# Last stage of a fused four-stage kernel: state kept for all blocks, another finishing order, outputs split between two engines

**Profiler page.** The page is one execution under the profiler, slowest core; times in us unless marked ns, Lnnn a source line. Parts: engine busy times, 40 slices in busy tenths (PEclk is TensorE's granted clock), DMA queues, the critical chain, the costliest instruction groups (busy, mean ns, idle before and its releaser), DMA issues.

```text
span 305.2 us, 6539 instructions
## 1 busy us (share of the span) xinstructions
PE 224.0 (73%) x1522; PEld 189.8 (62%) x1522; DVE 167.0 (55%) x671; ACT 125.8 (41%) x386; POOL 132.7 (43%) x210
## 2 busy tenths in 40 slices
PE   2675299897984538899999999984578676899300
PEld 1143274386962524799999999733577565799300
DVE  4964576379358972355555555411035666577920
ACT  2322144454415061466666666400255444476100
POOL 4677734002450366545555551077536752010270
PEclk9965555557995558999999999998659889799855
DMA  1211299633433111236545455431234443241010
GB/s 20 42 42 56 80 311 342 173 80 82 82 82 111 51 19 34 65 92 117 116 103 107 101 112 88 128 113 53 79 100 116 120 112 101 86 122 51 18 47 0
DMA packets 34024, 28.63 MB, mean 94 GB/s; under 512 B 7122, under 2 KB 26620, under 8 KB 33988
## 3 DMA queue, kind: packets, MB, share of 16 engines
q1 hardware_dynamic: 28420, 17.53, 23.3%
q0 software_dynamic: 2976, 5.97, 8.0%
q10 hardware_dynamic: 2592, 4.72, 5.4%
HBM read 23.54 MB, written 5.05 MB: 94 GB/s over the span
## 4 chain that ended last, share of the span: by engine, by line
PE 52%; DVE 14%; issue 11%; POOL 11%; ACTq 3%; ACT 2%; DMA 2%; another core or an unknown queue 1%; POOLq 0%; SPq 0%; DVEq 0%
PE bank L1013 17%; PE bank L1033 11%; PE bank L1080 7%; POOL big L488 5%; PE bank L905 3%; ACTq L802 2%; POOL ohp L569 2%; PE bank L946 2%; PE bank L1009 1%; PE bank L949 1%; PE bank L1077 1%; POOL out_dram L608 1%; DVE big L1461 1%; PE bank L867 1%
## 5 line engine op out<-in xcount | busy, mean ns | idle before, releaser
L588 POOL DMA_INDIRECT hg<-h_rows,map x39 | 37.1, 950 | 36.1 <-PE bank L1009 30.4
L1013 PE MATMUL bank<-hgT,ws 128*128 128x128 f32 x312 | 41.3, 275 | 0.9 <-DVE hgT L1389 0.9
L1033 PE MATMUL bank<-w,hid 128*128 x312 | 41.6, 276 | 0.3 <-issue 0.2
L601 POOL DMA_INDIRECT big<-expert_rows,sloti x32 | 30.9, 966 | 22.5 <-DMA expert_rows<-es 13.5
L1013 PEld LDWEIGHTS bank<-hgT,ws 128*128 128x128 f32 x312 | 37.9, 192 | 1.1 <-DVE hgT L1389 1.1
L1033 PEld LDWEIGHTS bank<-w,hid 128*128 128x128 f32 x312 | 38.0, 192 | 0.8 <-issue 0.6
L743 ACT ACTIVATE hid<-bank,bh 128x128 f32<-128x128 f32 x78 | 24.4, 364 | 32.2 <-PE bank L1013 19.7
L792 ACT ACTIVATE hid<-bank,bh 128x128 f32<-128x128 f32 x88 | 25.2, 370 | 25.0 <-PE bank L1013 10.5
L1397 DVE TENSOR_SCALAR hid<-bank,bh 128x128 f32<-128x128 f32 x78 | 23.8, 346 | 21.1 <-PE bank L1013 16.3
L1080 PE MATMUL bank<-wo,hid 128*128 x176 | 27.5, 307 | 8.0 <-issue 4.3
L1013 PE MATMUL bank<-big,ws 128*128 x176 | 28.1, 309 | 3.9 <-issue 1.9
(11 more groups left out here) (331 smaller groups left out, 389.9 us busy)
## 6 DMA issues: line engine op xcount, KB each, us to landing
ws<-in_L_cond_Wi_dram ACTq DMA_DIRECT2D x18, 256.0 KB
b2blk<-in_L_cond_exp_b_dram SPq DMA_DIRECT2D x39, 64.0 KB
expert_rows<-es SPq DMA_DIRECT2D x39, 64.0 KB
w<-in_L_cond_exp_w_dram SPq DMA_DIRECT2D x1, 2048.0 KB, 16.0
gb<-in_L_cond_gamma_dram SPq DMA_DIRECT2D x22, 64.0 KB, 2.7
gb<-in_L_cond_beta_dram SPq DMA_DIRECT2D x22, 64.0 KB, 3.0
h_rows<-big SPq DMA_DIRECT2D x4, 256.0 KB, 2.3
ws<-in_L_cond_Wi_dram SPq DMA_DIRECT2D x4, 256.0 KB
```

The source lines that it names most:

```text
L588: pool.indirect_dma_start(out=hg[:, b % RING, :], out_offset=None, in_=hdram, in_offset=bass.IndirectOffsetOnAxis(ap=map1[:, b:b + 1], axi ...
L601: pool.indirect_dma_start(out=yg[:, i, k, :], out_offset=None, in_=edram, in_offset=bass.IndirectOffsetOnAxis(ap=sloti[:, i, k:k + 1], axi ...
L1013: last = mm(ps[2 + 2 * (c // 2) + u][:, c % 2 * P:(c % 2 + 1) * P], ws[:, w, c * P:(c + 1) * P], rows, start=True, stop=True)
L1033: last = mm(ps[6 + u][:, 0:D], hid[:, u, c, :], w2[:, bass.ds(e, 1), c, :], start=(c == 0), stop=(c == FC - 1))
```

**Old kernel.**

- median of 3 runs: 305.18 us (304.41 to 307.22)
- the profiled execution, its own time: 306.95 us
- its span in the trace: 305.2 us
- TensorE matmul busy: 224.0 us, 73%
- VectorE busy: 167.0 us, 55%
- GpSimd busy: 132.7 us, 43%
- ScalarE busy: 125.8 us, 41%

**Computes.**

```python
def layer2(input_tensor, expert_idx, Wi, bi, Wo, bo, gamma, beta):   # (64, 32, 128)
    h = gelu(einsum('bsh,bhi->bsi', input_tensor, Wi[expert_idx]) + bi_b[:, None, :])
    o = einsum('bsi,bih->bsh', h, Wo[expert_idx]) + bo_b[:, None, :]
    r = o + input_tensor
    mu = mean(r, axis=-1); var = mean(square(r - mu), axis=-1)
    y = (r - mu) * rsqrt(var + 1e-12)
    return y * g_b[:, None, :] + be_b[:, None, :]

def layer3(embeddings, theta, phi):                                  # rotation of feature quads
    x0, x1, x2, x3 = embeddings.reshape(B, N, D // 4, 4) split on the last axis
    return stack([x0*ct + x1*st, -x0*st + x1*ct, x2*cp + x3*sp, -x2*sp + x3*cp], axis=-1)
```

**Patch.** The ring of eight becomes storage for all 22 blocks, so the waits that protected the ring go. Pairs are finished at the steps in a table, the last three after the last block. GpSimd runs two roots among the gathers and the others after them; a gather waits for the transpose five tiles earlier. Even blocks are stored by GpSimd, odd ones by SyncE. VectorE combines four tiles ahead in place of three, and the first block's `up2` stands before the second transpose.

```diff
-LEAD = 3
+LEAD = 4
-RN = 8
+FINISH = {6: (0,), 9: (1,), 11: (2,), 13: (3,), 15: (4,), 16: (5,), 18: (6,), 19: (7,), 21: (8, 9, 10)}
...
-        yn = big[:, YF:YF + RN * D].rearrange("p (j d) -> p j d", d=D)
+        yn = w2[:].rearrange("p e c d -> p (e c d)")[:, 0:NB2 * D].rearrange("p (j d) -> p j d", d=D)
...
@@ SyncE
             def out_of_block(j):
-                for q in range(SPT):
-                    sample = sp.value_load(samp[0:1, SPT * j + q:SPT * j + q + 1])
-                    if q == 0:
-                        sp.wait_ge(yo_ready, j // 2 + 1)
+                samples = [sp.value_load(samp[0:1, SPT * j + q:SPT * j + q + 1]) for q in range(SPT)]
+                sp.wait_ge(yo_ready, j // 2 + 1)
+                for q, sample in enumerate(samples):
                     sp.dma_start(...)
-            for j in range(NB2 - SCATTERED):
+            for j in range(1, NB2, 2):
                 out_of_block(j)
...
@@ GpSimd
             def power(m):
-                two = slice(2 * m % RN, 2 * m % RN + 2)
+                two = slice(2 * m, 2 * m + 2)
                 pool.wait_ge(ve2_ready, m + 1)
-                if m >= RN // 2:
-                    pool.wait_ge(n_yb, m - RN // 2 + 1)
...
             for i in range(TILES):
+                if i > RING:
+                    pool.wait_ge(xT2_ps, i - RING)
                 gather_y(i)
-                if i >= 7 and i % 2 == 1:
-                    power((i - 7) // 2)
-            for m in range((TILES - 6) // 2, NB2 // 2):
+                if i == 11:
+                    power(0)
+                if i == 13:
+                    power(1)
+            power(2)
+            power(3)
+            rows_out(0)
+            rows_out(2)
+            power(4)
+            rows_out(4)
+            power(5)
+            rows_out(6)
+            for m in range(6, NB2 // 2 - 1):
                 power(m)
-                if m - 1 >= (NB2 - SCATTERED) // 2:
-                    rows_out(2 * m - 2)
-                    rows_out(2 * m - 1)
-            rows_out(NB2 - 2)
-            rows_out(NB2 - 1)
+                rows_out(2 * m - 4)
+            power(NB2 // 2 - 1)
+            for j in range(NB2 - 6, NB2, 2):
+                rows_out(j)
...
@@ ScalarE
-            for i in range(LAG):
-                columns2(i)
+            columns2(0)
             residual2(0, 0)
+            columns2(1)
             hidden2(0, 0)
...
@@ TensorE
-            busy(LAST_BUSY[0], 6)
-            for i in range(LAG):
-                rows_T2(i)
-                if i == 0:
-                    busy(LAST_BUSY[1], 6)
+            busy(LAST_BUSY, 6)            # 28, was 24 and 12
+            rows_T2(0)
             up2(0, 0)
+            rows_T2(1)
...
@@ VectorE, measure
-                r, bank = j % RN, ps[6 + j % 2]
+                r, bank = j, ps[6 + j % 2]
-                if j >= RN:
-                    dve.wait_ge(rs2_ready, (j - RN) // 2 + 1)
-                if j >= RN:
-                    dve.wait_ge(n_yb, (j - RN) // 2 + 1)
...
-            for j in range(NB2 + 4):
+            for j in range(NB2):
                 if j + LEAD < TILES:
                     combine(j + LEAD)
-                if j < NB2:
-                    measure(j)
-                if j >= 5 and j % 2:
-                    scaled((j - 5) // 2)
-                    rotated((j - 5) // 2)
-                    turned((j - 5) // 2)
+                measure(j)
+                for m in FINISH.get(j, ()):
+                    scaled(m)
+                    rotated(m)
+                    turned(m)
```

More of the change, by code:

```diff
@@ L258, in cond_seq_kernel @@
         x2 = sb("x2", [P, RING, D])
-        st2, mv2 = sb("st2", [P, 6]), sb("mv2", [P, RN, 2])
-        ve2, rs2 = (sb(n, [P, RN]) for n in ("ve2", "rs2"))
+        st2, mv2 = sb("st2", [P, 6]), sb("mv2", [P, NB2, 2])
+        ve2, rs2 = (sb(n, [P, NB2]) for n in ("ve2", "rs2"))
         YF = 3 * NT + P
-        yn = big[:, YF:YF + RN * D].rearrange("p (j d) -> p j d", d=D)
-        yb, yc, ysn = (big[:, YF + k * D:YF + (k + 2) * D].rearrange("p (j d) -> p j d", d=D) for k in (RN, RN + 2, RN + 4))
+        yb, yc, ysn = (big[:, YF + k * D:YF + (k + 2) * D].rearrange("p (j d) -> p j d", d=D) for k in (0, 2, 4))
+        yn = w2[:].rearrange("p e c d -> p (e c d)")[:, 0:NB2 * D].rearrange("p (j d) -> p j d", d=D)
         yo = w1[:].rearrange("p e f -> p (e f)")[:, 0:NB2 * D].rearrange("p (j d) -> p j d", d=D)
@@ L293, in cond_seq_kernel @@
         GS_RANK2, GS_MAP2 = 14, 25
-        GS_BUSY, LOGIT_BUSY, STYLE_BUSY, GATHER_BUSY, LAST_BUSY = 2, 11, 1, 12, (24, 12)
+        GS_BUSY, LOGIT_BUSY, STYLE_BUSY, GATHER_BUSY, LAST_BUSY = 2, 11, 1, 12, 28
         GS_XT = (8, 9, 10, 11, 12, 13, 14, 16, 17, 18, 19, 20, 21, 21, 22, 22)
@@ L297, in cond_seq_kernel @@
         GS_RESP = (24, 26, 28, 29)
-        SCATTERED = 6
         RESP_BANK = (1, 2, 6, 7)
@@ L424, in out_of_block @@
             def out_of_block(j):
-                for q in range(SPT):
-                    sample = sp.value_load(samp[0:1, SPT * j + q:SPT * j + q + 1])
-                    if q == 0:
-                        sp.wait_ge(yo_ready, j // 2 + 1)
+                samples = [sp.value_load(samp[0:1, SPT * j + q:SPT * j + q + 1]) for q in range(SPT)]
+                sp.wait_ge(yo_ready, j // 2 + 1)
+                for q, sample in enumerate(samples):
                     sp.dma_start(out[bass.ds(sample, 1), :, :].rearrange("s t d -> (s t) d"),
                                  yo[q * T:(q + 1) * T, j, :], bounds_check="skip_entire_dma").then_inc(yo_stored, 16)
-            for j in range(NB2 - SCATTERED):
+            for j in range(1, NB2, 2):
                 out_of_block(j)
-            sp.wait_ge(yo_stored, 16 * SPT * (NB2 - SCATTERED))
-            sp.wait_ge(last_stored, 16 * SCATTERED)
+            sp.wait_ge(yo_stored, 16 * SPT * (NB2 // 2))
+            sp.wait_ge(last_stored, 16 * (NB2 // 2))
         @block.gpsimd
@@ L1459, in scaled @@
                 for k in range(2):
-                    r = (2 * m + k) % RN
+                    r = 2 * m + k
                     last = dve.scalar_tensor_tensor(yb[:, k, :], yn[:, r, :], rs2[:, r:r + 1], gb[:, 2 * m + k, 1, :], ALU.mult, ALU.add)
```

**Predicted.** The prediction took a loop through GpSimd, roots waiting for variances ahead of gathers, to pace the last stage until TensorE sets the pace: 305.2 - 12.8 + 1.5 - 2.5 = 291.4 us. It predicted 291 us, between 285 and 299.

**Outcome.** Faster: a run takes 3.7% less time than it did.

The kernel takes 292.89 us (median of 10 runs, 291.13 to 294.97) against 304.22 us (median of 10 runs of the kernel before): a ratio of 0.963, 95% interval 0.9595 to 0.9666, 11.3 us less. The profiled execution has a span of 291.2 us, 14.0 us less than the one before; 1.5 us of these lie ahead of the last stage, whose instructions alone were changed (the first gather starts at 197.52 us, before at 199.03 us, and between 197.75 and 201.45 us in the eight other traces), so they are the spread from run to run. By the medians the gain is 11.3 us: the traced execution of the kernel before took 306.95 us, 2.7 us over its median.

The account below looks back on a forecast made before the run.

Parts of the forecast that it names:

- main term: Blocks 5 to 14, last stage: without roots among the gathers, 2.4 us a block instead of 3.83 us, saving 12.8 us.
- The direction: Whole kernel: faster by over 1%, chance 0.88; within 1%, 0.07; slower, 0.05.
- the tail: After the last block: three pairs finished in 5.8 us, then one scatter and four stores, saving about 2.5 us.
- GpSimd's 36.9 us of waiting for variances: Last stage: nine roots wait 36.9 us for variances on GpSimd, with the next two tiles' gathers behind them.
- a harmless bound: Gathers in the last stage: held only by a transpose five tiles back, they run about twelve microseconds earlier.
- The first blocks: Blocks before 222 us: unchanged, as they wait for neither root nor ring.
- The loss of 1.5 us that was given back for VectorE's load: Blocks 5 to 14: VectorE's combining, measuring and finishing comes close to TensorE's pace, costing 1.5 us.
- The strongest way to the other side: Last stage: roots queue behind scatters, VectorE waits and holds PSUM banks; about 309 us, chance of slower 0.05.

**Why the prediction was right in its time and wrong in its main term.**

The prediction said 291 us, between 285 and 299, and the kernel takes 292.89 us, 11.3 us or 3.7% less than before. The direction came out, and the tail nearly. The main term, the saving in the nine blocks from the first product of block 5 to that of block 14, was twice too large, and it was put down to one cause where the runs show three that work together.

**The step that failed: the roots between the gathers pace blocks 5 to 14, and without them TensorE does a block in 2.4 us, which saves 12.8 us.** Blocks 5 to 14 went from 34.4 us to 28.0 us, 3.11 us a block, a saving of 6.4 us. The prediction took all of GpSimd's 36.9 us of waiting for variances as time in which gathers stood still. Only three of the nine waits, 11.2 us, stand ahead of a gather; the other six come after the last gather. When the kernel before had its roots four tiles later and its gathers held by a wait, no root waited ahead of a gather any more, and the nine blocks still took 31.9 us. So that place was worth some 2.5 us there, and 2.2 us when the roots were put back among the gathers of the changed kernel, each in one trace.

**What makes the kernel faster is three changes to the middle of the stage that hang together, and the shorter tail.** Each of the three, undone alone in the changed kernel, gives back about half of the 3.7%. As the three losses, 1.6, 1.7 and 2.1%, add up to more than the whole gain, the changes don't simply add:

- *VectorE combines four tiles ahead.* In the kernel before, the next tile was combined only after a block was measured and a pair finished, and TensorE waited 6.7 us in five places for it. With three tiles ahead again the changed kernel is at 0.979 of the kernel before. With four tiles ahead as the only change, the kernel before loses that wait (0.3 us are left), does the nine blocks in 31.4 us, and is at 0.993. The prediction read this wait as a consequence of the gathers; it came from the order of VectorE's own program.
- *The roots leave the gathers.* With them back the changed kernel is at 0.980; GpSimd waits 13.2 us for variances and the nine blocks take 30.2 us.
- *A gather waits for the transpose five tiles earlier.* Without this wait the changed kernel is at 0.984: it reaches block 5 not 29.9 but 42.1 us after the first gather, and gets back only 3.9 us on the next nine blocks. The prediction mentioned the wait as a harmless bound; it is what makes later roots pay. In the kernel before, the later roots alone made the time 1.037 of what it was, and with this wait added it was 0.989.

The wait of the gathers alone, and the storage for all blocks, the finishing order and the split of the outputs one by one, were not tried in the kernel before; what each of these is worth is not shown.

**Why the gathers may not run ahead freely.** While GpSimd issues gathers back to back, TensorE's results are seen late by engines that have nothing else to do. In the seven traces that start with 14 to 16 gathers in a row, the latest start in the first blocks comes 5.7 to 10.8 us after the recorded end of the product (5.7 us in the kernel before, 8.7 us in the changed one). In the two with 24 in a row it comes 10.8 and 18.6 us after it, and block 5 begins 42 to 43 us after the first gather in place of 29.9 to 32.5 us. In the changed kernel and in the two with 24 in a row, the engines go on 1.5 to 4.4 us after the last gather of the run was issued. The roots of the kernel before, by stopping GpSimd at the eighth tile for 7.1 us, kept the run at 16 without this being their purpose.

With one gather a tile the late answers to ScalarE's GELU are gone and the nine blocks take 20.9 us, so the missing half of the 12.8 us hangs on the gathers, by their number or by the pauses between them. The changed kernel still has two waits of 1.7 us each for late answers in that stretch, and after them TensorE's granted clock falls from 1.00 to 0.50 for some microseconds (eight matmuls then take 2.07 us in place of 1.06 us). Over the 28.0 us TensorE is idle for 4.1 us and its mean granted clock is 0.88, which is about 6.7 us at half the clock or 3.4 us lost, an estimate from these numbers; with one gather a tile it is idle for 0.2 us at a clock of 1.00. The idle time and the loss by the clock come to about 7.3 us more in the changed kernel, and the two kernels are 7.1 us apart here. In the kernel before, TensorE was idle for 9.4 us of the 34.4 us at a clock of 0.90: the change took idle time away and left the loss by the clock.

What delays the results is not settled. The Trainium skill, page Perfetto Trace Analysis, section Tensor Engine Instruction, says that the profiler computes a matmul's end from its size and doesn't observe it; the trace agrees in so far as the recorded ends lie up to 18.6 us ahead of the first engine that can use the result, and for that reason it can't tell a late matmul from a late signal.

**The tail.** Forecast was a saving of 2.5 us, by finishing three pairs (3 x 1.94 us) and then one scatter and four stores in place of six scatters and a root in a row. From the start of that finishing to the end it is 15.7 us against 19.2 us, a saving of 3.4 us; the kernel before, too, finished three pairs there, the third after 2.15 us of waiting for a root behind two scatters. From the statistics of the last block to the end all kernels with the old tail take 20.0 or 20.1 us and those with the new one and the full work 16.5 or 16.6 us, so this part stands by itself. Which of its parts, the finishing order, the split of the outputs or the storage, makes it is not shown.

**The first blocks** were forecast unchanged. In the two traces block 5 comes 2.6 us earlier after the first gather. With the order of the start put back the time does not change (0.961), so that order is not the reason; kernels whose runs of gathers are held or broken show 29.9 to 32.5 us here. Combining four tiles ahead is a candidate for some 2 us: alone it takes the kernel before from 32.5 to 30.4 us, and without it the changed kernel goes from 29.9 to 31.9 us, each in one trace.

**Why the number came out.** It was luck in part. In the traces the nine blocks gave 6.4 us, the tail 3.4 us, the first blocks 2.6 us, the start of the stage 1.5 us and the rest nothing: 14.0 us against the forecast 13.8 us. A main term of half the size was made up by terms that the prediction had left out, 1.5 us of them the spread between two executions; by the medians the gain is 11.3 us, 2.5 us under the forecast one. The loss of 1.5 us that was given back for VectorE's load is not seen: with half the gathers, and VectorE's load unchanged, the nine blocks run at 2.3 us each. The strongest way to the other side, VectorE waiting for roots that queue behind scatters, did not come about: no wait of a finishing step for a root is among the waits of the stage.

**What to carry to other kernels.**

A wait that is long in total on an engine off the path is no price: see which of its parts stand ahead of work that others need (here 11.2 of 36.9 us), ask which engine ends the wait of the engine that sets the pace, and look there for the order of its own program (here a combine behind a finishing step, 6.7 us). Before taking away what stops an engine that issues DMA, ask what the stop was holding back; moving the roots without holding the gathers cost 3.7%, and one wait on the consumer turned that into a gain of 1.1%. A sum that matches the measured time is not yet explained: here one term was twice its size and the others made up for it.

**What the runs showed of the hardware that was not expected.**

- Results of TensorE reach ScalarE, VectorE and GpSimd late while indirect gathers of 128 rows of 512 bytes are issued every 1.25 us. With 24 in a row VectorE started 16.5 us (in one kernel) and 10.8 us (in another) after the recorded end of the product that it waits for, and in both 4.3 to 4.4 us after the last gather's issue ended; with 14 to 16 in a row the latest start was 5.7 to 10.8 us late; with one gather a tile, and pauses between, no GELU step was late by more than 0.4 us. Whether the matmuls or their signals are late is open; no run took it apart.
- The granted clock of TensorE fell from 1.00 to 0.50 after pauses of the engine, in the kernel after at about 207, 217, 234 and 248 us, and eight matmuls then took 2.07 us in place of 1.06 us. The Trainium skill, page TensorE: Matmul & The Clock Gate, section What's actually happening, names the two rates, 1.2 GHz and 2.4 GHz; the rows agree with the factor of two. So a late answer costs twice, once as the wait and once as the slow matmuls behind it.
